# A recommendation tower in one kernel: first group in halves, Gram products in batches of four row tiles, two layer-1 chunks in three fp32r passes

### Which function is being tuned?

```python
e = jnp.stack([tbl_0[ids[:, 0]], ..., tbl_38[ids[:, 38]]], axis=1)   # 512 x 39 x 16
x0 = xk = e
for W in (f0, f1, f2):               # f0: 39*39 x 128; f1, f2: 128*39 x 128
    z = einsum('bfd,bgd->bfgd', x0, xk).reshape(b, f * g, d)
    cur = einsum('bpd,pm->bmd', z, W)
    outs.append(cur); xk = cur
z = sum(concatenate(outs, axis=1), axis=-1)          # 512 x 384
h = relu(concatenate([z, dense_ctx], 1) @ W_top1 + b_top1)
h = relu(h @ W_top2 + b_top2)
y = h @ W_top3
```

### Which lines change?

Three things. (1) Group 0 goes through gather, scratch, loads, pair products and layer 1 as two halves of 16 samples; the second half's layer 1 stands between the banks of tile 1. Gather indices come in one load, the filter f1 in two that are placed apart, and the loads of the top weights are issued later and by SyncE. (2) `cur2` keeps five tiles, and Gram products are made once per group, after bank 0 of the second tile, for all four tiles of the group before: each tile's product as four of 32 partitions and 80 columns, each 32 partitions into a bank of their own. These banks come from the layer-2 ring, which has six banks, and `gram` is filled by four ScalarE copies. The last batch is made after the last tile; its copies are shared by ScalarE and VectorE. (3) From group 2 on, chunks 2 and 5 of the seven layer-1 chunks are three fp32r passes; ScalarE makes the high part of the pairs, GpSimd the low part.

```diff
-RING = 5
+RING = 6
+SPLIT_FROM = 2
+SPLIT = (2, 5)
+FIRST = 2
+FIRST_B = GB // FIRST
+FIRST_K = P // FIRST_B
+FIRST_Q = -(-F // FIRST_K)
...
+RT = 4
+KT = P // RT
+SB = TB // RT
+BATCHES = GT // RT
+CUR2 = GT + 1
+GRAM_AT = (1, 0)
...
+def ring_order():
+    for n in range(NT):
+        for b in range(NB):
+            yield "layer2", n, b
+            for i, k in batches_after(n // GT, n % GT, b):
+                for h in range(RT):
+                    yield "gram", i * BATCHES + k, h
...
+            for h in range(FIRST):
+                for q in range(FIRST_Q):
+                    gather_first(h, q)
...
+            def split_pairs(group, k):      # on GpSimd
+                pool.wait_ge(pair_hi_made, splits(group, k))
+                nc.gpsimd.tensor_tensor(pair_lo[0:KC, :], rows[0:KC, 2 + SPLIT[k], :],
+                                        pair_hi[0:KC, :].bitcast(F32), ALU.subtract).then_inc(pair_lo_made, 1)
...
+            def copy_gram(batch, h):        # on ScalarE
+                act.wait_ge(gram_done, grams_through(batch))
...
+                gram_copy(nc.scalar.copy, batch, h).then_inc(gram_copied, 1)
...
+            def first_layer1(h, c):
+                pe.wait_ge(first_pairs, h * NC1 + c + 1)
+                nc.tensor.matmul((ring(RING - 1), l1)[h][:, 0:FIRST_ROW], ws[0:KC, c * M:(c + 1) * M],
+                                 rows[0:KC, 2 + c, half(h)], start=(c == 0),
+                                 stop=(c == NC1 - 1)).then_inc(layer1_chunks, 1)
...
             def layer1(group, c):
...
+                nc.tensor.matmul(l1[:, :], w_lo, hi, start=first, stop=False)
+                nc.tensor.matmul(l1[:, :], w_hi, lo, start=False, stop=False)
+                nc.tensor.matmul(l1[:, :], w_hi, hi, start=False, stop=last).then_inc(layer1_chunks, 1)
...
-                nc.tensor.matmul(gm[:, 0:TB * FG], cur2[:, n % 2, :],
-                                 e_block[:, i % 2, q, :, :].rearrange("p b f -> p (b f)"),
-                                 start=True, stop=True).then_inc(gram_done, 1)
+            def make_grams(batch):
+                i, k = divmod(batch, BATCHES)
+                pe.wait_ge(cur2_made, HALVES * RT * (batch + 1))
+                pe.wait_ge(block_in[i % 2], 16 * TB * (i // 2 + 1))
...
+                    for h in range(RT):
+                        bank_is_free(PLACE["gram", batch, h])
+                for t in range(RT):
+                    n = batch * RT + t
+                    for h in range(RT):
+                        at = slice(h * KT, (h + 1) * KT)
+                        nc.tensor.matmul(gram_bank(batch, h)[:, t * SB * FG:(t + 1) * SB * FG],
+                                         cur2[at, n % CUR2, :],
+                                         e_block[at, i % 2, n % GT, :, :].rearrange("p b f -> p (b f)"),
+                                         start=True, stop=True).then_inc(gram_done, 1)
...
+            pe.wait_ge(first_written[0], 16 * 3)
```

More of the change, by code:

```diff
@@ L76, in fields, with batches_after @@
     return range(b * FB, min(F, (b + 1) * FB))
+def batches_after(i, q, b):
+    return [(i - 1, k) for k in range(BATCHES)] if i > 0 and (q, b) == GRAM_AT else []
+def ring_order():
[5 more added lines that the diff above has]
+                    yield "gram", i * BATCHES + k, h
+IN_RING = list(ring_order())
+PLACE = {x: k for k, x in enumerate(IN_RING)}
+TAIL = len(IN_RING)
 DVE_PER_TILE = sum(len(fields(b)) for b in DVE_BANKS)
@@ L149, in cin_tower, with ring @@
         l1 = ps("l1")
-        gm = ps("gm")
+        def ring(k):
+            return l2[k % RING]
         ids_in = sem("ids_in")
@@ L204, in wait, with of_group, layer1_through, fillings @@
                 eng.wait_ge(s, value)
+        def of_group(group):
+            return group + 2
+        def layer1_through(group, c):
+            return (group + 1) * NC1 + c + 1
+        def fillings(group):
+            return group // LOOKED + (1 if group % LOOKED else 0)
         def wait_pairs(eng, group, c):
             if group == 0:
-                eng.wait_ge(first_pairs, c + 1)
+                eng.wait_ge(first_pairs, NC1 + c + 1)
             else:
                 eng.wait_ge(pairs_made, (group - 1) * NC1 + c + 1)
[L213 to L218, removed]
+        def grams_through(batch):
+            return (batch + 1) * RT * RT
+        def gram_copy(copy, batch, h):
+            at = batch * RT * TB
+            return copy(gram[:, :, at:at + RT * TB].rearrange("p f (t b) -> p f t b", b=TB)[:, :, :, h * SB:(h + 1) * SB],
+                        gram_bank(batch, h)[:, 0:RT * SB * FG].rearrange("p (t b f) -> p f t b", t=RT, f=FG))
+        def gram_bank(batch, h):
+            if batch == NG * BATCHES - 1:
+                return (ring(TAIL + 4), ring(TAIL + 5), et, l1)[h]
+            return ring(PLACE["gram", batch, h])
+        def splits(group, k):
+            return (group - SPLIT_FROM) * len(SPLIT) + k + 1
+        def ws_of(c):
+            return ws[0:KC, c * M:(c + 1) * M]
+        def split_ws_of(part, k):
+            return part[0:KC, k * M:(k + 1) * M]
+        def half(h):
+            return slice(h * FIRST_ROW, (h + 1) * FIRST_ROW)
+        def load_first(eng, h, c):
+            at = scratch_first.offset + (h * EXT + c * JC) * FIRST_ROW
+            eng.dma_start(rows[0:KC, 2 + c, half(h)],
+                          bass.AP(scratch_first.tensor, at, [[FIRST_ROW, F], [FIRST_ROW, JC], [1, FIRST_ROW]])
+                          ).then_inc((first_b_in[c], b_in[c])[h], 16)
+        def load_w1(eng, h):
+            eng.dma_start(w1_raw.rearrange("p (c n) -> p c n", n=W1_FIELDS * M)[:, W1_HALVES[h], :],
+                          f1.rearrange("c p n -> p c n")[:, W1_HALVES[h], :]).then_inc(w1_in[h], 16)
         @block.sync
@@ L250, in load_shifted @@
             def load_shifted(group, c):
-                wait(sp, layer1_chunks, (group - 1) * NC1 + c + 1)
+                sp.wait_ge(layer1_chunks, layer1_through(group - 1, c))
                 at = scratch.offset + (group * EXT + c * JC) * ROW
@@ L263, in load_block @@
                     at = slice(b * D, (b + 1) * D)
-                    sp.dma_start(e_block[at, group % 2, :, b, 0:F],
+                    sp.dma_start(e_block[at, group % 2, :, b % SB, 0:F],
                                  e_tile[at, group % 2, :, 0:F]).then_inc(block_in[group % 2], 16)
-            write_rows(0)
-            load_fields(0)
+            write_first(0)
+            load_first_fields(0)
+            for c in range(1, NC1, 2):
+                load_first(sp, 0, c)
+            write_first(1)
+            load_first_fields(1)
             for c in range(NC1):
-                load_shifted(0, c)
-            load_block(0)
+                load_first(sp, 1, c)
             write_rows(1)
@@ L299, in _, with make_indices, gather_first @@
         def _(pool):
-            pool.wait_ge(ids_in, 32)
-            def make_indices(groups):
+            pool.wait_ge(ids_in, 16)
+            def make_indices(groups, base):
                 n = groups.stop - groups.start
                 nc.gpsimd.tensor_tensor(idx[:, groups, :], raw_ids[:, groups, :],
-                                        base[:, :].unsqueeze(1).to_broadcast([P, n, LQ]),
+                                        raw_ids[:, base, :].unsqueeze(1).to_broadcast([P, n, LQ]),
                                         ALU.add).then_inc(idx_made, 1)
+            def gather_first(h, q):
+                n = P if q < FIRST_Q - 1 else FIRST_REM * FIRST_B
+                at = h * FIRST_Q + q
+                nc.gpsimd.indirect_dma_start(
+                    out=looked[0:n, 0, at, :], out_offset=None, in_=table,
+                    in_offset=bass.IndirectOffsetOnAxis(ap=idx[0:n, 0, at:at + 1], axis=0),
+                ).then_inc(first_gathered[h], 16)
             def gather(group, q):
                 r = group % LOOKED
-                if q == 0:
-                    wait(pool, written[r], 16 * 3 * (group // LOOKED))
+                if q == 0 and group == LOOKED:
+                    for h in range(FIRST):
+                        pool.wait_ge(first_written[h], 16 * 3)
+                elif q == 0 and group > LOOKED:
+                    pool.wait_ge(written[r], 16 * 3 * fillings(group - LOOKED))
                 n = P if q < LQ - 1 else LREM * GB
@@ L325, in _ @@
                 gather(1, q)
-            for q in range(EARLY):
+            for q in range(LQ):
                 gather(2, q)
@@ L351, in _, with cast_w1, split_pairs, copy_first_e @@
             act.dma_start(ws_b, w0b.rearrange("p c m -> p (c m)")).then_inc(w0_in, 16)
-            for h, cols in enumerate(W1_PARTS):
+            def cast_w1(h):
                 act.wait_ge(w1_in[h // 2], 16)
[L354 to L358, removed]
+                nc.scalar.copy(w1_hi[:, W1_PARTS[h]], w1_raw[:, W1_PARTS[h]]).then_inc(w1_hi_made, 1)
+            for h in range(2):
+                cast_w1(h)
```

(104 more changed lines are left out.)

283 lines of the change are left out of this document (181 added, 102 removed).

### What did one profiled run look like?

One profiled execution on the slowest core, in us unless ns is written; L12 is line 12 of the kernel. 1 busy time (PEld: TensorE's weight loads), 2 busy tenths in 40 slices (PEclk: granted clock), 3 DMA queues, 4 the chain that ended last, 5 costly groups with the idle time before them and its releaser, 6 DMA issues.

```text
span 662.7 us, 9261 instructions
## 1 busy us (share of the span) xinstructions
PE 632.6 (95%) x2531; PEld 462.7 (70%) x2531; DVE 556.9 (84%) x1175; ACT 516.2 (78%) x1682; POOL 303.8 (46%) x277
## 2 busy tenths in 40 slices
PE   0599999999999999999999999999999999999998
PEld 0467777777777777777777777777777777776673
DVE  2478988889897979898898989797989889899780
ACT  3066878888888888887888888888888787889582
POOL 5765758574637263727455473726362320001400
PEclk9999999999999999999999999999999999999999
DMA  6651422323213232322222221323232210401000
GB/s 222 166 139 17 119 57 80 86 56 74 62 50 81 50 79 42 78 54 66 55 66 69 58 62 50 78 54 79 42 78 53 63 30 6 159 0 33 0 1 0
DMA packets 67625, 43.39 MB, mean 65 GB/s; under 512 B 48491, under 2 KB 51563, under 8 KB 67190
## 3 DMA queue, kind: packets, MB, share of 16 engines
q1 hardware_dynamic: 61218, 39.82, 22.1%
q0 software_dynamic: 5120, 1.29, 2.2%
q10 hardware_dynamic: 1236, 1.70, 0.8%
HBM read 39.44 MB, written 2.07 MB: 63 GB/s over the span
## 4 chain that ended last, share of the span: by engine, by line
PE 72%; DVE 21%; issue 2%; DMA 2%; POOL 1%; SPq 1%; DVEq 0%; ACT 0%
PE l L584 16%; PE l L585 15%; PE l L586 15%; PE l L538 14%; DVE cur L476 10%; DVE acc L504 6%; PE gm L547 3%; PE l L599 2%; DVE cur_lo L462 2%; DVE prod L504 1%; POOL looked L313 1%; DVE acc L501 1%; PE gm L623 1%; PE gm L620 1%; PE gm L621 1%
## 5 line engine op out<-in xcount | busy, mean ns | idle before, releaser
L398 ACT ACTIVATE prod<-l,e_tile 128x128 f32<-128x128 f32 x1536 | 460.8, 507 | 93.7 <-PE l L586 79.7
L584 PE MATMUL l<-w_lo,cur_hi 128*128 128x512 f32 (+1 forms) x640 | 304.4, 476 | 4.3 <-issue 1.4
L585 PE MATMUL l<-w_hi,cur_lo 128*128 128x512 f32 (+1 forms) x640 | 247.8, 387 | 0.0
L586 PE MATMUL l<-w_hi,cur_hi 128*128 128x512 f32 (+1 forms) x640 | 246.8, 386 | 0.0
L504 DVE SCALAR_TENSOR_TENSOR acc<-l,e_tile,acc 128x128 f32<-128x128 f32 x704 | 202.4, 342 | 49.6 <-PE l L586 47.5
L476 DVE TENSOR_REDUCE cur<-prod 128x64 f32<-128x1664 f32 x128 | 239.9, 1875 | 0.1
L217 POOL TENSOR_TENSOR rows<-rows 117x512 f32<-117x512 f32 x105 | 135.3, 1299 | 201.4 <-DMA rows<-scratch 200.4
L313 POOL DMA_INDIRECT looked<-table,idx x160 | 156.6, 978 | 38.6 <-issue 33.4
L584 PEld LDWEIGHTS l<-w_lo,cur_hi 128*128 128x128 f32 x640 | 120.2, 188 | 64.9 <-DVE acc L504 22.7
L585 PEld LDWEIGHTS l<-w_hi,cur_lo 128*128 128x128 f32 x640 | 120.6, 188 | 44.7 <-issue 25.3
L586 PEld LDWEIGHTS l<-w_hi,cur_hi 128*128 128x128 f32 x640 | 120.2, 188 | 24.1
(11 more groups left out here) (49 smaller groups left out, 191.9 us busy)
## 6 DMA issues: line engine op xcount, KB each, us to landing
rows<-scratch SPq DMA_DIRECT2D x128, 234.0 KB
looked<-table,idx POOLq DMA_INDIRECT x160, 2.4
rows<-f SPq DMA_DIRECT2D x1, 2496.0 KB, 9.4
e_block<-e_tile SPq DMA_DIRECT2D x128, 9.8 KB
gram<-f SPq DMA_DIRECT2D x1, 1280.0 KB, 9.8
gram<-f SPq DMA_DIRECT2D x1, 1216.0 KB, 12.5
scratch<-looked SPq DMA_DIRECT2D x16, 72.0 KB, 2.2
wt<-w_top ACTq DMA_DIRECT2D x1, 768.0 KB, 4.7
```

Of the source, the lines that this page charges most:

```text
L398: last = nc.scalar.activation(prod[:, par, :, r * FB + j], l2[k % RING][:, j * M:(j + 1) * M], ACT.Copy, scale=e_tile[:, i % 2, q, f:f + 1])
L584: nc.tensor.matmul(out, hi, w1_lo[:, cols], start=True, stop=False)
L585: nc.tensor.matmul(out, lo, w1_hi[:, cols], start=False, stop=False)
L586: nc.tensor.matmul(out, hi, w1_hi[:, cols], start=False, stop=True).then_inc(layer2_bank, 1)
```

### What were the times without the change?

| | |
|---|---|
| median of three runs | 665.39 us |
| profiled execution: time, span | 664.59 us, 662.7 us |
| PE busy | 632.6 us, 95% |
| PEld (weight load) busy | 462.7 us, 70% |
| DVE busy | 556.9 us, 84% |
| ACT busy | 516.2 us, 78% |
| POOL busy | 303.8 us, 46% |
| chain that ended last | PE 72%, DVE 21%, issue 2%, DMA 2% |
| granted TensorE clock | 1.00 of full speed in all stretches |

### What was predicted before the run?

TensorE was taken as the limit from group 1 to the end of layer 1. 665.4 - 4.5 (split) - 8 (Gram) - 7 (start) + 1.5 (tail) = 647.4 us; predicted 647.5, between 635 and 660.

### What happened to the run time?

Faster: a run takes 2.9% less time than it did.

The kernel takes 645.47 us (median of six runs, 642.9 to 647.71) against 665.05 us before (664.39 to 666.17): a ratio of 0.9707, 95% interval 0.9683 to 0.973. The profiled execution took 645.27 us and its span is 643.5 us.

A forecast was written before the change was run, and what follows sets the result against it.

The forecast's parts named there:

- TensorE's sum of work sets the group's time: Group 1 to the end of layer 1: TensorE is the limit, 36 us a group; shortening its work shortens the kernel.
- VectorE's floor: Groups with layer 1: shortening TensorE's work helps only down to VectorE's 89% of it, about 32 us a group.
- The Gram term: Gram products, once a group: 2.16 us become 1.3 plus 0.3 for waits, saving 0.55 us in 14 groups, 8 us.
- four strips of 32 partitions overlap in the array: Gram products: row strips running wholly side by side would take 0.54 us instead of 2.16; with weight loads, 1.3 estimated.
- the prediction's strongest way to a slower kernel: Gram visits: strips don't overlap, 3.2 us a visit plus 1 for banks, 683 us in all; slower given 0.09.
- The split term: Layer-1 chunks: three passes of 0.23 us replace 0.86, saving 0.16 twice in 14 groups, 4.5 us.
- the four subtractions and casts go to engines with room: Split layer-1 chunks: their extra subtractions and casts go to engines with room; no cost in us was given.
- The start: Before layer 2: five gathers, not ten, before the first write (6 us), and halved loads and chunks; 7 us saved.
- The tail: Kernel end: Gram work of the last four tiles stands behind the last reduction, 1.5 us lost.
- the last group would gain nothing: Last group, without layer 1: VectorE works 16.73 of 17 us, so nothing is won there.
- both steady terms: Savings repeated in 14 groups: 8 us from the Gram products and 4.5 us from the split layer-1 chunks.

### Why was the prediction right in its sum, and which of its steps missed?

The forecast was 647.5 us, between 635 and 660, and faster; 645.47 was measured. The change is faster mainly because TensorE, the limit of the kernel, spends less on the Gram products: a calm group of four row tiles fell from 35.94 to 34.29 us, 1.3 of it from the Gram visits with the ring of six PSUM banks, 0.34 from the split chunks (two of the seven layer-1 chunks as three fp32r passes), and an earlier start gives 7.2 us more. The split chunks, taken over the whole kernel, cost time: with all chunks left in fp32 it took 636.8 us, 8.7 less, of which 6 are theirs by the group times (10.4 paid in group 1, 4.4 saved in groups 2 to 14). The rest is lower clock in group 0 and group 15 of the change's profile, which is not shown to come from the splitting.

**That TensorE's sum of work sets the group's time: right.** The distances between its matmuls, summed over a group's insertions, explain 1.59 of the 1.65 us that a calm group lost, and VectorE's floor was not reached (94 busy in 100 us).

**The Gram term, 0.55 us saved a group, 8 us in all: too small.** The prediction put one visit, which makes the sixteen small products of a group, at 1.3 us with 0.3 more for waits, against 2.16 us for the four large products before. The visit takes 1.28 us and the waits did not come in the calm groups. Before, the four products took 2.57 us, not 2.16, since once a group the pass behind one of them waited 0.37 us for a ring bank. So 1.3 us were saved, 17 us over 13 groups. What of it is the sixth bank and what the visit was not run apart; by the distances it is 0.37 and 0.92.

**That four strips of 32 partitions overlap in the array, on which that term rested: shown.** The same sixteen products, ordered so that neighbours share a strip, took 2.80 us a visit instead of 1.28, and the kernel 674.6 us. An estimate from the rows says the same: a record of 512 fp32 columns takes 0.43 us, so 32 records of 80 columns one after another would take about 2.15 us, more than the visit does. In the other order neighbours share a PSUM bank too; whether strip or bank keeps them from overlapping was not run apart. This order does what the prediction's strongest way to a slower kernel feared, which had the strips not overlap and put a visit at 3.2 us and the end at 683. The Trainium skill has tiles of different rows load weights and multiply in parallel (TensorEngine Tiling (Array Packing), Key Properties), and the runs agree. The Trainium skill's page TensorE: Matmul & The Clock Gate (Part 3: Packing small matmuls) gives 3.07 times the speed for four such tiles at 512 columns; here, at 80 columns in fp32, it is 2.80 / 1.28 = 2.2 times.

**The split term, 0.16 us twice in 14 groups, 4.5 us saved: right in size, but it left out what it costs.** A split chunk takes 0.71 us against 0.86, and a calm group took 34.29 us with split chunks and 34.63 without, 4.4 us over 13 groups. The step that failed is that "the four subtractions and casts go to engines with room". GpSimd had room but its order did not suit: at the first group that is split it makes all seven pair products and ten gathers before the low part, and TensorE waits 4.2 us, then 2.3 for the second chunk. Behind both waits the granted clock is at the lower level, so group 1 took 45.05 us where it takes 34.62 without split chunks. The bill is 10.4 us, 6.6 of them waits, the rest work at half the clock. With the low parts of that group made earlier, group 1 took 35.4 us and the next one 41.0; with the splits begun a group later, that one took 42.0. The wait is owed once; by the trace it lets GpSimd get ahead, as in the later groups GpSimd waits some 4.3 us for ScalarE's high part.

**The start, 7 us: right at the end of group 0, wrong at the place it was said of.** The prediction took 6 us for five gathers and 1 for all the rest off the 38.16 us at which layer 2 starts. Layer 2 starts 13.3 us earlier, and group 0 ends 7.2 us earlier. With the first write held back for all ten gathers layer 2 started 8.7 us later and group 0 ended 6.1 us later, and the kernel took 651.7 us, 6.2 more. So of the earlier start of layer 2 the gathers are 8.7 us and the halved loads and chunks 4.6, and group 0 gave back 2.6 and 3.5 of that, which leaves 6.1 and 1.1. Part of it goes to two waits of TensorE, of 1.2 us for the filter's second part and of 1.1 for a bank that VectorE reads, and to the lower clock behind them, until 35.2 us. With that load issued earlier both waits were gone, but layer 2 started 3.3 us later, and the time was 643.7 us, within the spread of the change's own runs. That 7.2 matches the 7 is partly luck: four kernels with the same code in group 0 kept the clock up there and ended the group at 71.5 to 72.3 us instead of 73.6, 8.5 to 9.3 earlier than before the change.

**The tail, 1.5 us lost: did not come.** From the last reduction to the end it was 48.1 us before and after. Before, TensorE was still at the top layer's first chunks when the last reduction ended, and made the last Gram product 1.0 us after it; now these chunks are done by then, the visit of 1.1 us starts 0.06 us after the reduction, and the four copies are shared by two engines. That the last group would gain nothing was right: 29.2 us before, 29.3 without split chunks. In the profile of the change it was 30.9, with a granted clock of 0.94.

So a steady part mis-sized by 9 us (-21.5 measured for groups 2 to 14, where -12.5 was the sum of both steady terms over 14 groups) stands against 7.7 us in group 1, 1.7 in group 15, and a tail 1.5 us cheaper than feared. The sum was near because these errors cancel, which is luck.

### What carries over to other kernels?

When TensorE streams without a gap, price an insertion by the distance between the matmuls around it, before and after, and not by its own rows: that shows the waits hidden behind it, and it explained the steady gain to 0.06 us. Work given to an engine with idle time must also stand early enough in that engine's order; one late first use cost more here (10.4 us) than thirteen groups of the saving returned (4.4 us). Products over few partitions pay when neighbours use different strips of the array; the order of the loops decided between 1.28 and 2.80 us a visit.

### What did the runs show of the hardware that was not expected?

The granted clock fell to its lower level of 1.2 GHz behind waits of 1 to 2 us, and in a stretch without a wait. In the change it was at half speed from 31.9 to 35.2 us, behind two waits of 1.2 and 1.1 us with three passes (0.96 us) between them. In the kernel with the products strip by strip it fell behind Gram visits of 2.66 us, in which TensorE never stood idle but neighbouring products shared a strip of 32 partitions; six groups in a row paid 1.6 us each for it, the other calm ones didn't. A wait of 1.65 us ahead of the last group's visit was followed by the lower clock in the profile of the change (group 15: 30.91 us), while one of 1.67 us at the same place, with the splits begun at group 3, was not (29.27 us). What decides between such cases is not settled by these runs.
